# Six small loads issued from ScalarE's queue instead of SyncE's, in a gated cross-attention and routed FFN block

## The chip, the cores and the metric

One Trainium2 chip, eight cores. Each core computes 256 of the 2048 tokens; no core waits for another. The time is that of the device in microseconds, taken on the slowest core. Two runs of the kernel before gave 78.66 and 79.89 us, median 79.27. A profiled run also lists the span of every core, from its first to its last instruction.

## The reference, cut to what matters

```
x: (4, 512, 1024)   ctx: (4, 64, 1024)   all float32
n  = layernorm(x)
Q  = n @ Wq.T + bq            K = ctx @ Wk.T + bk
x1 = x + tanh(g_xattn) * softmax(Q @ K.T / 32) @ ctx
m  = layernorm(x1)
routing = softmax(m @ gate_w.T)                      # 8 experts
s_in, s_out = routing @ in_scale, routing @ out_scale
y  = x1 + tanh(g_ffn) * ((m * s_in) @ sign(W).T * s_out + bias)
```

The small inputs are the two gates (one number each), bq and bk (1024 each) and gate_w (8 x 1024). The large ones are Wq, Wk and W (4 MB each).

## The kernel before

Each core has 64 rows of context, of one batch, and two tiles of 128 tokens. The program is written by hand for each engine, with semaphores between them, so every queue runs in the order of its text.

**Stage K.** Wk is read in eight chunks of 128 rows (wk 0 to wk 7, the last in two halves). Each chunk but those used whole is split into a rounded high part (ScalarE, `round_high`, line 490) and the remainder (VectorE, `subtract_high`, line 654), and TensorE sums both parts against the turned context (`products`, line 903). Before that, TensorE turns the context (line 888), ScalarE and VectorE split it (`ctxT_split`, lines 482 and 639), and TensorE runs ten warming products on constants (line 879), five ahead of the turning and five behind it. The key bias is added as one more product (line 916), from rows that GpSimd rounds (lines 444 to 448) once it has zeroed their places and they have landed. K is turned in line 929.

**Stage Q.** The same with Wq against K: what comes out is K times Wq, which the scores use with the raw tokens. Between the chunks stand the statistics of the tokens, the query bias (ScalarE line 520, VectorE line 702), tanh of the gates (line 521) and the turning of the gate rows (line 947). The four semaphore counts concerned are `small_loaded` (48: two gates and bq), `gw_loaded`, `bk_loaded` and `bk_zero`.

**Scores and FFN.** From about 45 us on: scores, softmax, attention, routing, and two FFN products per tile (line 1089) against sign(W), which ScalarE makes (lines 583, 588) from W in the place of Wk.

**Loads.** All are issued from SyncE (SP), in this order: ctx, wk 0, a wait for GpSimd's first zeros (`bk_zero`), the key bias twice, wk 1 to wk 4, the two gates, wk 5 to wk 7, wq 0 and 1, two halves of the first token tile, bq, the gate rows, wq 2, the input scales, wq 3 to wq 7, the rest, and, once K is done, W. A gate is one number spread over 128 partitions; the query bias is 128 rows of 8 numbers. Except for a table load, ScalarE's program begins with the wait for the turned context in line 481.

Of the kernel before, what the change touches and what calls it, by code (L numbers as in the profile page):

```python
# [19 lines left out]
def gated_cross_attention_and_routed_ffn(nc, x_rows, ctx_rows, g_xattn, g_ffn, wq_rows, bq_cols, wk_cols, bk,  # L20
# [12 lines left out]
    P = 128  # L33
# [10 lines left out]
    GRP = 32  # L44
# [27 lines left out]
    with ctx:  # L72
        def sb(name, shape, dt=f32):
            return ctx.enter_context(nc.sbuf_tensor(name, shape, dt))

        def sem(name):
            return ctx.enter_context(nc.semaphore(name))
# [17 lines left out]
        bqT = sb("bqT", [P, CH])  # L95
        bq_split = sb("bq_split", [P, CH, 2], f32r)
        bk_raw = sb("bk_raw", [GRP + 1, D])
# [6 lines left out]
        gw = sb("gw", [E, D])  # L104
# [7 lines left out]
        gates = sb("gates", [P, 2])  # L112
# [70 lines left out]
        def input_steps(t, c):  # L183

            return t * len(input_pieces[0]) + 1 + sum(c >= last for _, last, _ in input_pieces[t])
# [11 lines left out]
        gw_loaded = sem("gw_loaded")  # L197
        scale_loaded = [sem(f"scale_loaded{n}") for n in range(2)]
        small_loaded = sem("small_loaded")
        bias_loaded = sem("bias_loaded")  # L200
        bk_loaded = sem("bk_loaded")
# [12 lines left out]
        bk_zero = sem("bk_zero")  # L214
# [87 lines left out]
        def half(h):  # L302
            return slice(h * H, (h + 1) * H)

        def chunks(h):
            return slice(h * HC, (h + 1) * HC)
# [4 lines left out]
        def turned(b):  # L311

            return b[:, 0:HC * NC].rearrange("p (c n) -> p c n", n=NC)
# [36 lines left out]
        @block.sync  # L350
        def _(sp):
            def load_halves(dst, src, loaded):

                for h in range(2):
                    sp.dma_start(dst[:, CH - 1, half(h)], src[(CH - 1) * P:, half(h)]).then_inc(loaded[CH - 1 + h], 16)

            def load_x(t, h):
                sp.dma_start(x_sb[:, t, half(h)], x_rows[t * P:(t + 1) * P, half(h)]).then_inc(x_loaded[2 * t + h], 16)

            def load_scales(n, src):  # L360
                for g in range(4):
                    sp.dma_start(scale_raw[g * GRP:g * GRP + E, n, :], src).then_inc(scale_loaded[n], 16)

            sp.dma_start(ctx_sb[HI, :], ctx_rows).then_inc(ctx_loaded, 16)
            for c in range(CH - 1):
                sp.dma_start(wk_sb[:, c, :], wk_cols[c * P:(c + 1) * P, :]).then_inc(wk_loaded[c], 16)  # L366
                if c == 0:
                    sp.wait_ge(bk_zero, 1)
                    for row in (0, GRP):
                        sp.dma_start(bk_raw[row:row + 1, :], bk.rearrange("(a n) -> a n", a=1)).then_inc(bk_loaded, 16)  # L370
                if c == 4:
                    for n, gate in enumerate((g_xattn, g_ffn)):
                        sp.dma_start(gates[:, n:n + 1], gate.rearrange("(a n) -> a n", a=1).to_broadcast([P, 1])).then_inc(small_loaded, 16)
            load_halves(wk_sb, wk_cols, wk_loaded)
            sp.wait_ge(scale_zero, 1)
            for c in range(CH - 1):
                sp.dma_start(wq_sb[:, c, :], wq_rows[c * P:(c + 1) * P, :]).then_inc(wq_loaded[c], 16)
                if c == 1:
                    load_x(0, 0)
                    load_x(0, 1)  # L380
                    sp.dma_start(bqT[:, :], bq_cols).then_inc(small_loaded, 16)
                    sp.dma_start(gw[:, :], gate_w).then_inc(gw_loaded, 16)
                if c == 2:
                    load_scales(0, in_scale)
            load_halves(wq_sb, wq_rows, wq_loaded)
            load_x(1, 0)
            load_scales(1, out_scale)
            load_x(1, 1)

            sp.wait_ge(k_made, len(PARTS))  # L390
            for c in range(CH):
                sp.dma_start(w_raw[:, c, :], w_cols[c * P:(c + 1) * P, :]).then_inc(w_loaded[c], 16)
            sp.dma_start(bias_wide[:, :], ffn_bias.rearrange("(a n) -> a n", a=1).to_broadcast([P, D])).then_inc(bias_loaded, 16)

            parts = [(t, *part[1:]) for t in range(NT) for part in ffn_parts[t]]
            for i, (t, first, width) in enumerate(parts):
                sp.wait_ge(y_ready, i + 1)
                sp.dma_start(y_rows[t * P:(t + 1) * P, first:first + width], y_sb[:, t, first:first + width]).then_inc(y_stored, 16)
            sp.wait_ge(y_stored, 16 * len(parts))
# [77 lines left out]

        @block.scalar
        def _(act):
            for h in range(2):  # L480
                act.wait_ge(ctxT_made, h + 1)
                nc.scalar.activation(ctxT_split[:, chunks(h), 0, :], turned(bank[2 + h]), ACT.Copy).then_inc(ctxT_hi_ready, 1)
# [137 lines left out]
        def _(dve):  # L620
# [28 lines left out]
            def subtract_high(w, c):  # L649

                hi, lo = place(w, c)
                for q, (src, cols, _) in enumerate(chunk_parts(w, c)):
                    dve.wait_ge(w_hi_ready, split_steps(w, c, q))
                    nc.vector.tensor_tensor(lo[:, cols], src, hi[:, cols].bitcast(f32), ALU.subtract).then_inc(w_lo_ready, 1)  # L654
# [536 lines left out]
```

## Time and profile before

| | us |
|---|---|
| median of two runs | 79.27 |
| the profiled execution | 79.22 |
| its span on the slowest core (7) | 77.4 |
| spans of all cores | 74.4 to 77.4 |
| PE busy | 64.6 (83%) |
| DVE busy | 54.7 (71%) |
| ACT busy | 40.6 (52%) |
| POOL busy | 34.5 (45%) |

All times of the profile are from the slowest core unless another is named, in us from its first instruction. PE is TensorE, DVE VectorE, ACT ScalarE, POOL GpSimd, SP SyncE; PEld is TensorE's loading of weights. SPq is the issue of a DMA from SyncE. "Idle before" names the time that an engine stood still ahead of an instruction, and what ended it. The granted clock is the share of TensorE's full clock that it was given. The DMA share is the mean busy share of the core's 16 DMA engines; it can read slightly over 1.

### The profile page before, as it was taken

To read this page: it belongs to the slowest core of one execution; us is meant where nothing else is said; L and a number is where in the kernel's file an instruction comes from. 1 tells how busy PE (TensorE), PEld (TensorE's weight loads), DVE (VectorE), ACT (ScalarE), POOL (GpSimd) and SP (SyncE) were. 2 spreads that over 40 slices of the span, in tenths; PEclk is the share of its full clock that TensorE was granted. 3 is DMA by queue.
4 is the path that set the end of the run, shared out by engine and by line. 5 is a ranking of instruction groups with operands and counts; after the bars stand their busy time and mean duration, and the time that the engine had idled before them with its cause. 6 is when DMAs were issued, how large, how long until landed. Compare 5 with 4: busy or idle time off the path is not lost.

```text
span 77.4 us, 1193 instructions; the slowest of 8 cores (74.4 to 77.4 us)
## 1 busy us (share of the span) xinstructions
PE 64.6 (83%) x351; PEld 49.5 (64%) x351; DVE 54.7 (71%) x131; ACT 40.6 (52%) x82; POOL 34.5 (45%) x28
## 2 busy tenths in 40 slices
PE   2929977633799999995799999999999999999930
PEld 1134545522674996793576789788678778889920
DVE  4107937809970337999999998995969896897640
ACT  6009058255720089575392388779898893260000
POOL 6933999996000004999306997020002797000000
PEclk9999999999555799999999999999999999999999
DMA  0899898289999999999999999841000000015321
GB/s 0 193 260 220 231 294 269 62 350 382 352 301 302 318 265 354 359 322 306 253 374 400 381 320 292 243 169 47 19 0 0 0 0 0 8 48 220 137 70 68
DMA packets 5849, 15.84 MB, mean 205 GB/s; under 512 B 1098, under 2 KB 1354, under 8 KB 5844
## 3 DMA queue, kind: packets, MB, share of 16 engines
q1 hardware_dynamic: 5844, 15.78, 64.8%
q8 instruction: 3, 0.05, 0.3%
q14 instruction: 2, 0.02, 0.2%
HBM read 14.73 MB, written 1.05 MB: 204 GB/s over the span
## 4 chain that ended last, share of the span: by engine, by line
PE 49%; DVE 24%; DMA 15%; ACT 3%; SPq 2%; POOL 2%; issue 1%; POOLq 0%
PE bank L1089 20%; DMA wk_sb<-in_wk_cols 15%; DVE signT L654 11%; PE bank L903 8%; PE bank L1010 5%; DVE xc L681 3%; ACT signT L490 3%; PE bank L1066 2%; PE bank L1055 2%; DVE st L624 2%; SPq L366 2%; PE bank L916 1%; PE bank L958 1%; DVE aT_lo L654 1%; DVE aT_hi L654 1%
## 5 line engine op out<-in xcount | busy, mean ns | idle before, releaser
L433 POOL TENSOR_SCALAR scale_split<-scale_raw,low_rows 128x1024 fp32r<-128x1024 f32 x2 | 6.8, 3399 | 15.3 <-DMA scale_raw<-in_in_scale 11.4
L903 PE MATMUL bank<-signT,ctxT_split 128*128 128x256 f32 (+1 forms) x30 | 7.2, 364 | 4.7 <-DVE signT L654 2.9
L654 DVE TENSOR_TENSOR signT<-wk_sb,signT 128x1024 fp32r<-128x1024 f32 (+2 forms) x7 | 7.7, 1129 | 3.8 <-ACT signT L490 3.8
L1089 PE MATMUL bank<-signT,aT_hi 128*128 128x512 f32 (+1 forms) x40 | 9.9, 356 | 0.0
L1089 PE MATMUL bank<-signT,aT_lo 128*128 128x512 f32 (+1 forms) x40 | 9.8, 354 | 0.0
L903 PEld LDWEIGHTS bank<-signT,ctxT_split 128*128 128x128 f32 x30 | 5.3, 211 | 6.4 <-DVE signT L654 3.5
L490 ACT ACTIVATE signT<-wk_sb 128x1024 fp32r<-128x1024 f32 (+2 forms) x7 | 5.6, 811 | 5.3 <-DMA wk_sb<-in_wk_cols 5.2
L1089 PEld LDWEIGHTS bank<-signT,aT_hi 128*128 128x128 f32 x40 | 6.5, 188 | 1.3 <-issue 0.2
L1089 PEld LDWEIGHTS bank<-signT,aT_lo 128*128 128x128 f32 x40 | 6.5, 188 | 0.9
L583 ACT ACTIVATE signT<-wk_sb 128x512 fp32r<-128x512 f32 x12 | 7.0, 623 | 0.0
L654 DVE TENSOR_TENSOR signT<-wq_sb,signT 128x1024 fp32r<-128x1024 f32 (+2 forms) x7 | 6.4, 955 | 0.7 <-ACT signT L490 0.7
L879 PE MATMUL bank<-filler 128*128 128x512 bf16 x10 | 4.6, 629 | 1.4 <-DVE filler L631 1.4
L438 POOL TENSOR_TENSOR scale_split<-scale_raw,scale_split 128x1024 fp32r<-128x1024 f32 x2 | 5.7, 2840 | 0.2
L418 POOL TENSOR_TENSOR rstd<-var,neg_half 128x1 f32<-128x1 f32 x2 | 1.1, 548 | 10.4 <-DVE var L776 10.4
L903 PE MATMUL bank<-signT,kT_split 128*128 128x256 f32 (+1 forms) x28 | 5.6, 336 | 0.0
L476 POOL TENSOR_TENSOR wq_sb<-xc,bias_wide 128x1024 f32<-128x1024 f32 x2 | 4.8, 2406 | 1.2 <-DVE bias_wide L817 1.1
L490 ACT ACTIVATE signT<-wq_sb 128x1024 fp32r<-128x1024 f32 (+2 forms) x7 | 4.9, 747 | 0.6 <-DMA wq_sb<-in_wq_rows 0.6
L903 PEld LDWEIGHTS bank<-signT,kT_split 128*128 128x128 f32 x28 | 4.4, 188 | 0.9 <-DVE signT L654 0.3
L1010 PE MATMUL bank<-kqgT,xcT 128*128 128x136 f32 x32 | 4.4, 282 | 0.0
L1010 PEld LDWEIGHTS bank<-kqgT,xcT 128*128 128x128 f32 x32 | 4.1, 190 | 0.2
L903 PE MATMUL bank<-wk_sb,ctxT_split 128*128 128x512 f32 (+1 forms) x8 | 4.2, 655 | 0.0
L452 POOL TENSOR_SCALAR ctx_sb<-ctx_sb,stats_ctx 128x1024 f32<-128x1024 f32 x1 | 3.9, 3857 | 0.1
(151 smaller groups left out, 141.0 us busy)
## 6 DMA issues: line engine op xcount, KB each, us to landing
wk_sb<-in_w_cols SPq DMA_DIRECT2D x8, 512.0 KB, 17.6
wk_sb<-in_wk_cols SPq DMA_DIRECT2D x7, 512.0 KB, 8.9
wq_sb<-in_wq_rows SPq DMA_DIRECT2D x7, 512.0 KB, 15.0
x_sb<-in_x_rows SPq DMA_DIRECT2D x4, 256.0 KB, 15.0
out_y<-wq_sb SPq DMA_DIRECT2D x3, 256.0 KB, 2.4
wk_sb<-in_wk_cols SPq DMA_DIRECT2D x2, 256.0 KB, 12.6
wq_sb<-in_wq_rows SPq DMA_DIRECT2D x2, 256.0 KB, 16.4
bias_wide<-in_ffn_bias SPq DMA_DIRECT2D x1, 512.0 KB, 20.1
```

The source lines that it names most:

```text
L433: nc.gpsimd.tensor_scalar(scale_split[:, n, :], scale_raw[:, n, :], low_rows[:, 0:1], None, ALU.mult).then_inc(scale_hi, 1)
L438: nc.gpsimd.tensor_tensor(scale_split[:, n, :], scale_raw[:, n, :], scale_split[:, n, :].bitcast(f32), ALU.subtract).then_inc(scale_ready, 1)
L452: nc.gpsimd.tensor_scalar(ctx_sb[:, :], ctx_sb[:, :], stats_ctx[:, 0:1], None, ALU.subtract).then_inc(cc_ready, 1)
L476: nc.gpsimd.tensor_tensor(x1b[:, t, :], xc[:, t, :], bias_wide[:, :], ALU.add).then_inc(x1b_ready, 1)
L490: nc.scalar.activation(place(w, c)[0][:, cols], src, ACT.Copy).then_inc(w_hi_ready, 1)
L583: nc.scalar.activation(signT[:, c, half(h)], w_raw[:, c, half(h)], ACT.Sign).then_inc(sign_ready, 1)
L654: nc.vector.tensor_tensor(lo[:, cols], src, hi[:, cols].bitcast(f32), ALU.subtract).then_inc(w_lo_ready, 1)
L681: nc.vector.tensor_scalar(xc[:, t, half(0)], x_sb[:, t, half(0)], stats_x[:, t, 0:1], None, ALU.subtract).then_inc(xc_first, 1)
L879: nc.tensor.matmul(bank[b][:, :], filler[:, 0:P], filler[:, :], start=True, stop=True)
L903: last = nc.tensor.matmul(bank[BANKS[w][q]][:, 0:cols.stop - cols.start], stationary.rearrange("p a n -> p (a n)"), moving[:, cols], start ...
L1010: last = nc.tensor.matmul(small(t)[:, 0:SW], xcT[:, t, c, :], kqgT[:, c, :], start=(c == 0), stop=(c == CH - 1))
L1089: last = nc.tensor.matmul(b[:, 0:width], (aT_hi, aT_lo)[i][:, t, c, :], signT[:, c, first:first + width], start=(c == 0 and i == 0), stop= ...
```

## The change

The loads of the two gates, the query bias, the gate rows and the key bias leave SyncE's program and become the first six DMA issues of ScalarE's, in that order; the wait for GpSimd's zeros goes along with the key bias. Semaphores, sizes and what waits for them stay as they are.

```diff
--- before.py
+++ after.py
@@ -364,13 +364,6 @@
             sp.dma_start(ctx_sb[HI, :], ctx_rows).then_inc(ctx_loaded, 16)
             for c in range(CH - 1):
                 sp.dma_start(wk_sb[:, c, :], wk_cols[c * P:(c + 1) * P, :]).then_inc(wk_loaded[c], 16)
-                if c == 0:
-                    sp.wait_ge(bk_zero, 1)
-                    for row in (0, GRP):
-                        sp.dma_start(bk_raw[row:row + 1, :], bk.rearrange("(a n) -> a n", a=1)).then_inc(bk_loaded, 16)
-                if c == 4:
-                    for n, gate in enumerate((g_xattn, g_ffn)):
-                        sp.dma_start(gates[:, n:n + 1], gate.rearrange("(a n) -> a n", a=1).to_broadcast([P, 1])).then_inc(small_loaded, 16)
             load_halves(wk_sb, wk_cols, wk_loaded)
             sp.wait_ge(scale_zero, 1)
             for c in range(CH - 1):
@@ -378,8 +371,6 @@
                 if c == 1:
                     load_x(0, 0)
                     load_x(0, 1)
-                    sp.dma_start(bqT[:, :], bq_cols).then_inc(small_loaded, 16)
-                    sp.dma_start(gw[:, :], gate_w).then_inc(gw_loaded, 16)
                 if c == 2:
                     load_scales(0, in_scale)
             load_halves(wq_sb, wq_rows, wq_loaded)
@@ -477,6 +468,13 @@
 
         @block.scalar
         def _(act):
+            for n, gate in enumerate((g_xattn, g_ffn)):
+                act.dma_start(gates[:, n:n + 1], gate.rearrange("(a n) -> a n", a=1).to_broadcast([P, 1])).then_inc(small_loaded, 16)
+            act.dma_start(bqT[:, :], bq_cols).then_inc(small_loaded, 16)
+            act.dma_start(gw[:, :], gate_w).then_inc(gw_loaded, 16)
+            act.wait_ge(bk_zero, 1)
+            for row in (0, GRP):
+                act.dma_start(bk_raw[row:row + 1, :], bk.rearrange("(a n) -> a n", a=1)).then_inc(bk_loaded, 16)
             for h in range(2):
                 act.wait_ge(ctxT_made, h + 1)
                 nc.scalar.activation(ctxT_split[:, chunks(h), 0, :], turned(bank[2 + h]), ACT.Copy).then_inc(ctxT_hi_ready, 1)
```

## Rows read from the trace of the kernel before

**Rows 1.** Spans of the cores: us, mean granted TensorE clock.

```profile
core 1: 74.4 us, clock 0.977
...
core 5: 76.5 us, clock 0.976
...
core 7: 77.4 us, clock 0.954
```

**Rows 2.** The page, chain that ended last, summed by line.

```profile
PE bank L1089 20%; DMA wk_sb<-in_wk_cols 15%; DVE signT L654 11%; PE bank L903 8%; PE bank L1010 5%; DVE xc L681 3%; ACT signT L490 3%; PE bank L1066 2%; PE bank L1055 2%; DVE st L624 2%; SPq L366 2%; PE bank L916 1%; PE bank L958 1%; DVE aT_lo L654 1%; DVE aT_hi L654 1%
```

**Rows 3.** The chain in order of time: start us, us, what.

```profile
4.40 11.74 DMA wk_sb<-in_wk_cols
```

**Rows 4.** ScalarE's timeline: start us, us, engine, line, operation [idle before, releaser].

```profile
0.72 1.28 ACT L482 ACT_TABLE_LOAD   x1 [0.72 <-PEq L1184]
5.93 0.81 ACT L482 ACTIVATE ctxT_split<-bank 128x256 fp32r<-128x256 f32 x2 [3.93 <-PE bank L888]
...
12.88 1.06 ACT L490 ACTIVATE signT<-wk_sb 128x1024 fp32r<-128x1024 f32 x1 [0.29 <-DMA wk_sb<-in_wk_cols]
16.16 1.06 ACT L490 ACTIVATE signT<-wk_sb 128x1024 fp32r<-128x1024 f32 x1 [2.23 <-DMA wk_sb<-in_wk_cols]
17.99 1.06 ACT L490 ACTIVATE aT_hi<-wk_sb 128x1024 fp32r<-128x1024 f32 x1 [0.77 <-DMA wk_sb<-in_wk_cols]
...
29.64 0.22 ACT L520 ACTIVATE bq_split<-bqT 128x8 fp32r<-128x8 f32 x1
```

**Rows 5.** Stretches of core 7, then 12 to 16 us of core 5.

```profile
core 7: us, PE busy (x) PEld busy (x) DVE busy (x) ACT busy (x) POOL busy (x), PEclk, DMA share, GB/s
2.00:12.00 10.00, 7.74 (x27) 3.74 (x24) 4.43 (x10) 3.35 (x6) 7.27 (x10) 1.00 0.97 245
12.00:16.00 4.00, 3.09 (x15) 2.37 (x15) 2.75 (x3) 1.65 (x2) 3.93 (x2) 1.00 0.48 156
16.00:26.00 10.00, 7.02 (x19) 4.83 (x19) 5.45 (x6) 4.10 (x6) 2.53 (x2) 0.66 1.03 350
...
core 5: us, PE busy (x) PEld busy (x) DVE busy (x) ACT busy (x) POOL busy (x), PEclk, DMA share, GB/s
12.00:16.00 4.00, 3.21 (x16) 2.39 (x17) 3.05 (x3) 2.95 (x3) 3.93 (x2) 1.00 0.63 215
```

**Rows 6.** SyncE's DMA issues in order of time: start us, us.

```profile
2.38 0.64 SPq L370 DMA_DIRECT2D bk_raw<-in_bk  x2
...
4.87 0.57 SPq L373 DMA_DIRECT2D gates<-in_g_xattn  x1
5.49 0.87 SPq L373 DMA_DIRECT2D gates<-in_g_ffn  x1
...
14.02 0.85 SPq L381 DMA_DIRECT2D bqT<-in_bq_cols  x1
14.91 0.59 SPq L382 DMA_DIRECT2D gw<-in_gate_w  x1
```

**Rows 7.** DMA issues: queue, size, median us from issue to landing.

```profile
gates<-in_g_xattn SPq DMA_DIRECT2D x1, 0.5 KB, 11.2
gates<-in_g_ffn SPq DMA_DIRECT2D x1, 0.5 KB, 11.4
```

**Rows 8.** Timeline of core 7, VectorE and TensorE.

```profile
6.35 0.85 DVE L639 TENSOR_TENSOR ctxT_split<-bank,ctxT_split 128x256 fp32r<-128x256 f32 x2 [4.20 <-ACT ctxT_split L482]
...
8.36 2.14 PE L903 MATMUL bank<-wk_sb,ctxT_split 128*128 128x512 f32 x6
...
27.17 1.89 PE L929 MATMUL bank<-pairs,rows_sb 128*128 128x64 f32 x16
```

**Rows 9.** Costliest groups: busy us, mean ns | idle before them.

```profile
L433 POOL TENSOR_SCALAR scale_split<-scale_raw,low_rows 128x1024 fp32r<-128x1024 f32 x2 | 6.8, 3399 | 15.3 <-DMA scale_raw<-in_in_scale 11.4
...
L583 ACT ACTIVATE signT<-wk_sb 128x512 fp32r<-128x512 f32 x12 | 7.0, 623 | 0.0
```

**Rows 10.** Timeline of core 1, TensorE.

```profile
23.05 1.22 PE L929 MATMUL bank<-pairs,rows_sb 128*128 128x64 f32 x10
```

## The prediction

> **What bounds the kernel now.** I first read the spans of the cores: the slowest is core 7 with 77.4 us, the next core 5 with 76.5, the fastest core 1 with 74.4 [rows 1]. The metric is the slowest core, so core 7 is followed, with core 5 as the next limit. The chain that ended last, summed by line, has TensorE's FFN products (line 1089) first, the load of wk_sb second with 15%, and VectorE's weight split (line 654) third [rows 2]. Put in order of time, that load is one piece, from 4.40 us for 11.74 us, to 16.14 us [rows 3]: the fifth weight chunk, wk 4. Before 16 us nothing else on the chain costs much; behind it compute engines follow without a long gap.
>
> ScalarE's timeline shows this arrival from the other side. The pass over wk 3 starts at 12.88, that over wk 4 only at 16.16 after 2.23 us of idling on its DMA, that over wk 5 at 17.99 after another 0.77 [rows 4]. ctx and wk 0 to wk 4 are 0.26 + 5 x 0.52 = 2.9 MB; at the 245 GB/s that the DMA engines move from 2 us on [rows 5] they would be there at 2 + 11.8 = 13.8 us.
>
> Then I ask what the 16 DMA engines did in that gap. From 2 to 12 us they are busy for 0.97 of the time, from 16 to 26 for 1.03, but from 12 to 16 for 0.48, at 156 GB/s against 350 afterwards [rows 5]. So 4 x (1 - 0.48) = **2.08 us** of the whole load stream is lost there, with work for more than 10 us already queued. Core 5 loses 4 x 0.37 = 1.48 us in the same stretch [rows 5]. SyncE's timeline tells what lies at this place in the queue: behind wk 4 it issues the two gate loads, at 4.87 and 5.49 [rows 6], which land 11.2 and 11.4 us later, at 16.07 and 16.89 [rows 7]. Each spreads one 4-byte number over 128 partitions. In place and time the hole is that of the gates; that they cause it, and by waiting rather than by work, is my inference: 1 KB in all is no work for 16 engines.
>
> **The change, part by part.**
>
> *The gates leave SP's queue.* If their waiting no longer holds up the descriptors of wk behind them, wk 4 and all that follows land up to 2.08 us earlier on core 7. ScalarE's pass over wk 3 ends at 12.88 + 1.06 = 13.94, so it is ready for a chunk that lands at 14.06. Next late would then be wk 5, whose remaining wait was 0.77 us, and it moves with the stream. Bounds for this term: 0 (the hole moves with the gates and lies ahead of everything) and 2.08. I take 2.08, as the row of the hole itself is the nearest one.
>
> *The rest of the small loads leaves SP.* SP's issues of the key bias (0.64 us, two), the gates (0.57 and 0.87), the query bias (0.85) and the gate rows (0.59) go [rows 6], 3.52 us in all, and the wait for POOL's zeros ahead of the key bias with them. SP issues wk 1 to wk 3 about 1 us earlier, wk 5 to 7 and wq and x 2.5 us and more. Landings follow 6 us and more behind the issue there, since the DMA engines are the limit: busy 0.97 of 2 to 12 us [rows 5], so earlier issue can fill at most 0.03 x 10 = 0.3 us. Taken as 0, cover: the queued transfers. If the hole shrinks only partly, this term does not grow. The wq, x and scale loads all sit behind, and gain what the stream gains.
>
> *ScalarE gets six issues ahead of its work.* By SP's durations 3.52 us, and five gaps of 0.05 us (4.87 + 0.57 to 5.49): 3.8 us. It also waits for POOL's first zeros, which SP had by 2.38 [rows 6]; ScalarE reaches that wait near 3.8, so it costs nothing. Behind these stand the table load of 1.28 us, and then the first copy of ctxT at 5.93 [rows 4]. 0.72 + 3.8 + 1.28 = 5.8: just in time on core 7. If each issue took the longest of these, 0.92 with its gap, it would be 0.72 + 5.5 + 1.28 = 7.5, late by 1.6. Cover: VectorE ends its part of ctxT at 7.20 while TensorE, behind warming products, starts on wk 0 at 8.36 [rows 8], 1.16 us later. So the cost is 0, at worst 0.4 us in the first products, and those have the arrival of wk 4 ahead of them to catch up. If that cover were gone, ctxT would be delayed one for one. Who waits for ScalarE here: VectorE's low part of ctxT, its statistics of ctx, and POOL's centring behind them. I take 0.
>
> *The key bias lands at another time.* It is issued near 4.0 instead of 2.38, but on a queue with little ahead. POOL casts it and then centres ctx; TensorE wants it only after wk 5. Between 1.6 us later and 2 us earlier; taken as 0, with POOL's later wait for the scale loads, 15.3 us in two parts, as cover [rows 9].
>
> *The query bias and gate rows come early.* The query bias is issued at 14.02 and read by ScalarE at 29.64, 15.6 us later [rows 4, 6]; with the 11.4 us to landing of the gates [rows 7] some 4 us are slack. Worth nothing now, but if the K stage moves up by 3 us this would have been the next wait, and it is removed too.
>
> *Does the gain reach the end?* The K stage's turned products run on core 7 at 27.17 [rows 8]. The signs of the FFN weights never idle before any of their 12 pieces [rows 9], and those loads also move up with the stream. The stretch from 27 us to the end is compute, chained one behind the other, so I let the gain through whole.
>
> Sum by core: core 7 77.4 - 2.08 = 75.3; core 5 76.5 - 1.48 = 75.0. The slowest is at 75.3. The profiled execution took 79.22 us with a span of 77.4, so 1.8 us lie around the span, and it stands 0.05 us under the median 79.27 of the two runs. 75.3 + 1.8 = **77.1 us**.
>
> **The rivals.**
>
> *A. The hole moves with the gates (nothing gained).* All queues use the same 16 DMA engines. If each engine stands still while it waits for its 4-byte reads, whoever asked, then the same 2.08 us lie at the start: ctx and wk 0 to wk 3 come 2 us later and wk 4 as before. For it: the hole shows engines idle with queued work. Against it: the 4-byte packets lie in the same queue as that work, so the trace cannot tell a waiting queue from a waiting engine. The time is 79.2 us. The Trainium skill, "DMA: Bandwidth & Descriptors", section "Issuing engines are not separate DMA queues", says that issuing from several engines saves only the sequencer's time for the issue; by that rule the sum would be 79.2. The same page, section "Queues, rings and completion order", has each DMA engine alternate between the queues that hold work for it, which speaks for the forecast. No row here shows two queues side by side, so neither is settled.
>
> *B. The hole goes and the TensorE clock holds.* From 16 to 26 us core 7 is granted 0.66 on average [rows 5], that is, it spends most of it at 1.2 GHz, after a stretch with little for TensorE to do. On core 1 the K stage runs at full clock and turns at 23.05 [rows 10], 4.1 us ahead of core 7's 27.17, with a span 3.0 us shorter [rows 1]. 2.1 of these could be the hole, the rest clock. With an even supply of chunks, TensorE's idle gap is shorter. But all eight cores must keep the clock, and the next ones are at 75.0 by the sum. If core 7 gains 2.0 of the 4.1 by the clock and the next ones half of that, the slowest is near 75.0 - 1.0 = 74.0 to 74.3, and the time 76.0 us.
>
> *C. The start gets worse.* The gates come first in ScalarE's program, so their packets and the 128 short ones of the query bias reach each DMA engine together with ctx. If the engines stall on them, the hole of 2.08 us is not hidden, and it delays ctx; TensorE's warming products stand behind ctx in its program, so its first product slides by up to the same 2.1 us, to 10.4, and the load stream may not recover since the bias and gate loads add a second hole. Priced at half of the first for half of the packets (8 per engine against 16, from 128 against 256 partitions), that is 1.0 us, and a clock dip at a busier place up to 0.9, the part of the 3.0 us between the spans of cores 7 and 1 [rows 1] that the hole's 2.1 leaves. Together 79.2 + 1.9 = 81.1 us. It decides once ScalarE's first copy of ctxT comes later than 5.93 + 1.16 = 7.1 us [rows 4, 8]. Against it: at the start no queued work stands behind the gates on their own queue, and ctx has its descriptors out as early as they have.
>
> *D. The change does not do what it says.* ScalarE could hang behind SP in making descriptors and hand its loads over late. SP's issues last 0.5 to 0.9 us with a lightly filled queue; the biases then land still well before use. That ends as A or C.
>
> **How the numbers follow.** Forecast 77.1: 0.42 (between 76.3 and 78.0, by a hole that closes by 1.2 to 2.1 us and a little clock). A: 0.30. B: 0.15. C: 0.13. The two runs differ by 1.2 us, so 2%, 1.6 us, is about what a measurement of this kernel tells from no change. Faster by over 2% means under 77.7: all of B and three quarters of the forecast case, 0.15 + 0.32 = 0.47. Slower by over 2% means over 80.9: most of C, 0.10. Within 2%: 0.43. The range reaches from within B, 75.4, through A with its scatter, to 79.9; it leaves out C and the lower edge of B.
>
> **What would show it.** Right: no stretch between 10 and 18 us with a DMA share under 0.8; ScalarE's passes over wk 3, wk 4 and wk 5 about 1.5 us apart; K's turned products near 25 us on core 7; the gates landing before 6 us. ScalarE's first copy still by 6 us shows that the six issues are covered. Wrong, case A: ctx lands near 7 us and wk 4 still near 16. Case C: TensorE's first product after 10 us and a longer stage K. B: a granted clock of 1.0 through 16 to 26 us. The forecast would also be wrong if wk landed earlier but the Q stage then waited for wq or x, which would give the gain back before 44 us.

## The result: slower by 3.5%

The changed kernel takes 82.17 us (median of 11 runs) against 79.40 us before (10 runs on the same chip). The ratio is 1.035, with a 95% interval of 1.021 to 1.049. The forecast was 77.1 us. The profiled execution of the changed kernel took 81.74 us with a span of 79.9 us on its slowest core, so 1.8 us lie around the span, as before. Some executions of each of these kernels run longer while one half of the chip gets a lower clock: the medians include them, the ratios and intervals leave them out.

The lines below come from the changed kernel, whose line numbers are smaller by 2 in most engines' programs and by 9 in GpSimd's. First its cores (span, granted clock), beside [rows 1]:

```profile
core 0: 76.8 us, clock 0.956
core 1: 79.9 us, clock 0.955
core 2: 79.8 us, clock 0.936
...
core 5: 79.6 us, clock 0.974
...
core 7: 78.7 us, clock 0.935
```

The slowest are now cores 1, 2 and 5, and core 0 is 3 us faster. That spread turns out to be a measurement in itself. Next, stretches of core 1, to be held against [rows 5]:

```profile
core 1: us, PE busy (x) PEld busy (x) DVE busy (x) ACT busy (x) POOL busy (x), PEclk, DMA share, GB/s
2.00:8.00 6.00, 3.40 (x15) 1.51 (x13) 0.68 (x3) 2.17 (x4) 2.55 (x6) 1.00 0.54 65
8.00:12.00 4.00, 3.53 (x8) 1.40 (x7) 2.61 (x7) 0.94 (x1) 0.00 (x0) 1.00 0.98 361
12.00:16.00 4.00, 1.41 (x7) 0.76 (x5) 1.59 (x1) 2.12 (x2) 1.91 (x3) 1.00 1.02 336
16.00:26.00 10.00, 7.43 (x28) 6.21 (x29) 10.00 (x7) 5.17 (x7) 9.75 (x4) 0.66 1.02 318
```

The hole at 12 to 16 us is gone: the DMA share is 1.02 there, where core 7 had 0.48 before. But there is a larger one at the start: 0.54 and **65 GB/s for six whole microseconds**. At the 361 GB/s of the next stretch, those six microseconds move what 1.1 us could. The other cores moved 66 to 134 GB/s in them, and before, all eight cores moved 224 to 252. This is core 1 before:

```profile
core 1: us, PE busy (x) PEld busy (x) DVE busy (x) ACT busy (x) POOL busy (x), PEclk, DMA share, GB/s
2.00:8.00 6.00, 5.44 (x19) 2.49 (x17) 2.72 (x7) 1.83 (x4) 3.59 (x8) 1.00 0.92 236
```

The loads that were issued in the first microseconds of core 1 (size, us from issue to landing):

```profile
ctx_sb<-in_ctx_rows SPq DMA_DIRECT2D x1, 256.0 KB, 5.5
...
gates<-in_g_xattn ACTq DMA_DIRECT2D x1, 0.5 KB, 2.7
gates<-in_g_ffn ACTq DMA_DIRECT2D x1, 0.5 KB, 7.1
```

The gates take 2.7 and 7.1 us to land. Nearly all bytes of this stretch are those of ctx and wk, which stand in SyncE's queue, and they are held up although the gates stand in ScalarE's. So it is not the queue of the gates alone that stands still but the DMA engines behind both queues. ctx took 5.5 us here against 3.5 on core 1 before, but that delay is not evidence for the gates: without them it is there too, with 5.4 us on core 1 (run 6 below).

The timeline of core 1 shows what came of ScalarE's six issues (ACTq is ScalarE's queue) and what came after:

```profile
2.81 2.85 ACTq L477 DMA_DIRECT2D bk_raw<-in_bk  x2
...
5.69 1.28 ACT L480 ACT_TABLE_LOAD   x1 [5.69 <-issue]
...
7.05 0.81 ACT L480 ACTIVATE ctxT_split<-bank 128x256 fp32r<-128x256 f32 x2
...
10.15 2.55 PE L901 MATMUL bank<-wk_sb,ctxT_split 128*128 128x512 f32 x6 [0.47 <-DMA wk_sb<-in_wk_cols]
...
13.94 0.28 POOL L435 CAST bk_rows<-bk_rows_raw 33x128 fp32r<-33x128 f32 x1 [9.38 <-DMA bk_raw<-in_bk]
```

The two key bias issues, 0.64 us together on SyncE [rows 6], took 2.85 us here (2.04 to 2.85 on six cores, 0.64 on cores 0 and 4). The table load ends at 6.97, the first copy of ctxT starts at 7.05, TensorE's first product at 10.15 when wk 0 has landed. The last line is the one that matters most: GpSimd's first step on the key bias starts at **13.94 us**. It had waited 9.4 us for its DMA, against 2.5 us on core 7 before.

From there on GpSimd and VectorE work on the same stretch of time. Here is core 5:

```profile
13.63 0.28 POOL L435 CAST bk_rows<-bk_rows_raw 33x128 fp32r<-33x128 f32 x1 [9.08 <-DMA bk_raw<-in_bk]
...
14.09 8.43 DVE L652 TENSOR_TENSOR signT<-wk_sb,signT 128x1024 fp32r<-128x1024 f32 x4 [3.47 <-ACT signT L488]
...
15.10 3.21 POOL L439 TENSOR_TENSOR bk_split<-bk_raw,bk_split 1x1024 fp32r<-1x1024 f32 x1
...
18.42 4.76 POOL L443 TENSOR_SCALAR ctx_sb<-ctx_sb,stats_ctx 128x1024 f32<-128x1024 f32 x1
...
24.63 2.68 POOL L447 TENSOR_TENSOR ctx_split<-ctx_sb,ctx_split 64x1024 fp32r<-64x1024 f32 x1
25.02 3.52 DVE L652 TENSOR_TENSOR signT<-wk_sb,signT 128x512 fp32r<-128x512 f32 x3
```

Four VectorE passes over wk take 8.43 us, 2.1 us each on average (2.0, 3.2, 1.2 and 2.1 in turn); such a pass takes 1.2 us when GpSimd is quiet. GpSimd's long step takes 4.76 us, and 2.85 in run 10 below, where it lies ahead of VectorE's passes. The three short passes at 25.02 take 3.52 us, against 1.35 on core 7 before: the first of them ends only after GpSimd's last step has ended at 27.31. On core 1 the seven passes that write signT sum to 11.9 us, with 7.7 us on core 7 before:

```profile
L652 DVE TENSOR_TENSOR signT<-wk_sb,signT 128x1024 fp32r<-128x1024 f32 (+2 forms) x7 | 11.9, 1757 | 3.7 <-ACT signT L488 3.7
```

K is turned there (line 927) at

```profile
29.49 1.89 PE L927 MATMUL bank<-pairs,rows_sb 128*128 128x64 f32 x16
```

against 23.05 us on core 1 before [rows 10] and 27.17 on core 7 [rows 8]. Core 0, where the key bias landed earlier, has both events four microseconds earlier:

```profile
9.90 0.28 POOL L435 CAST bk_rows<-bk_rows_raw 33x128 fp32r<-33x128 f32 x1 [5.35 <-DMA bk_raw<-in_bk]
...
25.73 3.17 PE L927 MATMUL bank<-pairs,rows_sb 128*128 128x64 f32 x16
```

From GpSimd's first key bias step to the turning of K it is 15.55 us on core 1 and 15.83 on core 0. On the other six cores it is 15.56, 15.55, 15.83, 15.55, 15.57 and 15.54. The wk chunks of these cores landed up to 3 us apart, and from ScalarE's pass over wk 5 to the turning of K it is 8.6 to 10.3 us, while the distance to GpSimd's start is the same within 0.3 us. **In the changed kernel the end of stage K follows GpSimd's start, on every core.** The late weights alone fit less well: the pass over wk 5 starts at 16.8 to 19.2 us before and at 16.8 to 20.1 after, 0.7 us later on average over the cores, but K is turned 2.8 us later. That GpSimd's late start is the cause, and not only a companion of late loads, is for the experiments to show.

### The profile page after: what moved, and what is told of

Its sections match the earlier page's. It is cut to its first block, busy times and chain, and to the rows that moved or that the text cites. A ratio compares the mean times of both kernels' runs of the same rounds, so it can differ in the third digit from the quotient of the medians.

```text
span 79.9 us, 1193 instructions; the slowest of 8 cores (76.8 to 79.9 us)
## 1 busy us (share of the span) xinstructions
PE 64.1 (80%) x351; PEld 49.2 (62%) x351; DVE 59.9 (75%) x131; ACT 40.7 (51%) x82; POOL 37.9 (47%) x28
## 4 chain that ended last, share of the span: by engine, by line
PE 42%; DVE 35%; DMA 14%; ACT 3%; SPq 1%; issue 1%
DVE signT L652 21%; PE bank L1087 19%; DMA wk_sb<-in_wk_cols 14%; PE bank L1008 5%; PE bank L901 4%; DVE aT_lo L652 3%; DVE xc L679 3%; DVE aT_hi L652 3%; ACT signT L488 3%; PE bank L1064 2%; PE bank L1053 2%; DVE st L622 2%; PE bank L956 1%; PE bank L1001 1%; PE bank L935 1%; PE bank L1041 1%
## 5 line engine op out<-in xcount | busy, mean ns | idle before, releaser
L652 DVE TENSOR_TENSOR signT<-wk_sb,signT 128x1024 fp32r<-128x1024 f32 (+2 forms) x7 | 11.9, 1757 | 3.7 <-ACT signT L488 3.7
L901 PE MATMUL bank<-signT,ctxT_split 128*128 128x256 f32 (+1 forms) x30 | 8.0, 416 | 5.8 <-DVE signT L652 4.0
L424 POOL TENSOR_SCALAR scale_split<-scale_raw,low_rows 128x1024 fp32r<-128x1024 f32 x2 | 8.1, 4037 | 6.7 <-DMA scale_raw<-in_in_scale 4.4
L901 PEld LDWEIGHTS bank<-signT,ctxT_split 128*128 128x128 f32 x30 | 6.2, 257 | 7.5 <-DVE signT L652 4.7
L409 POOL TENSOR_TENSOR rstd<-var,neg_half 128x1 f32<-128x1 f32 x2 | 1.1, 548 | 10.5 <-DVE var L774 10.5
L637 DVE TENSOR_TENSOR ctxT_split<-bank,ctxT_split 128x256 fp32r<-128x256 f32 x2 | 0.8, 424 | 5.3 <-ACT ctxT_split L480 5.3
L443 POOL TENSOR_SCALAR ctx_sb<-ctx_sb,stats_ctx 128x1024 f32<-128x1024 f32 x1 | 4.8, 4757 | 0.1
```

The lines of the kernel that those rows point to most:

```text
L424: nc.gpsimd.tensor_scalar(scale_split[:, n, :], scale_raw[:, n, :], low_rows[:, 0:1], None, ALU.mult).then_inc(scale_hi, 1)
L443: nc.gpsimd.tensor_scalar(ctx_sb[:, :], ctx_sb[:, :], stats_ctx[:, 0:1], None, ALU.subtract).then_inc(cc_ready, 1)
L901: last = nc.tensor.matmul(bank[BANKS[w][q]][:, 0:cols.stop - cols.start], stationary.rearrange("p a n -> p (a n)"), moving[:, cols], start ...
```

## The experiments

Four theories were put to the test. Theory 1: the gates' 4-byte reads stop all DMA engines, wherever they are issued. Theory 2: the late key bias puts GpSimd beside VectorE. Theory 3: ScalarE starts late. Theory 4, formed after the first eight runs, joins 1 and 2. The lines of GpSimd and the others are from the slowest or a typical core, which is named. Ratios are to the kernel before on the same chip; the runs were spread over several chips, so ratios of different runs are compared with less certainty than their intervals alone say.

| run | ratio | 95% interval |
|---|---|---|
| the change | 1.035 | 1.021 to 1.049 |
| 1, gates alone to ScalarE | 1.005 | 0.997 to 1.013 |
| 2, the other four loads alone | 0.993 | 0.985 to 1.001 |
| 3, the change, key bias back | 1.007 | 0.998 to 1.016 |
| 4, before, gates not loaded | 0.970 | 0.954 to 0.986 |
| 5, the change, GpSimd reordered | 1.078 | 1.057 to 1.100 |
| 6, the change, gates not loaded | 0.987 | 0.980 to 0.993 |
| 7, before, key bias late | 1.011 | 0.987 to 1.034 |
| 8, before, gates read once | 0.993 | 0.983 to 1.002 |
| 9, the change, key bias first | none | too few comparable runs |
| 10, the change, key bias not loaded | 1.012 | 1.001 to 1.023 |
| 11, as 8, five rounds | 0.982 | 0.975 to 0.990 |

**Run 1, the gates alone.**

```diff
-                if c == 4:
-                    for n, gate in enumerate((g_xattn, g_ffn)):
-                        sp.dma_start(gates[:, n:n + 1], ...)
 def _(act):
+            for n, gate in enumerate((g_xattn, g_ffn)):
+                act.dma_start(gates[:, n:n + 1], ...)
```

> Only the two gate loads move to the head of ScalarE's queue; the key bias, query bias and gate rows stay in SyncE's. Theory 1 (the DMA engines as a whole stand still while they serve the gates' 4-byte reads, whichever queue holds them): the DMA share falls under 0.4 somewhere between 2 and 8 us, ctx and the first weight chunks land later, and the ratio to the kernel before is 1.015 to 1.04. Theory 2 (what costs is the late key bias, whose GpSimd chain then runs beside VectorE's weight splits): the key bias keeps its place, so the ratio is 0.98 to 1.01. Theory 3 (ScalarE's late start, by its own issues and the table load behind them): two issues end near 1.6 us, so no loss, 0.98 to 1.0.

Core 1, stretches:

```profile
core 1: us, PE busy (x) PEld busy (x) DVE busy (x) ACT busy (x) POOL busy (x), PEclk, DMA share, GB/s
2.00:8.00 6.00, 4.14 (x17) 1.77 (x15) 1.42 (x5) 2.52 (x4) 2.56 (x6) 1.00 0.49 112
12.00:16.00 4.00, 2.23 (x11) 1.74 (x12) 3.80 (x3) 2.28 (x3) 3.90 (x2) 1.00 1.00 312
```

The standstill at the start is there (0.49, 112 GB/s) with nothing but 1 KB of gates on the second queue, and the hole at 12 to 16 us is closed. So the mechanism of theory 1 holds, but its size was wrong: 0.5%, with an interval that holds no change, not 1.5 to 4. What is lost at the start is, by the total time, nearly what is won back at 12 us. This is the rival "the hole moves", which alone gives no change.

**Run 2, the other four loads alone.**

```diff
-                    sp.dma_start(bk_raw[row:row + 1, :], ...)   # behind wk 0, twice
-                    sp.dma_start(bqT[:, :], bq_cols)
-                    sp.dma_start(gw[:, :], gate_w)
 def _(act):
+            act.dma_start(bqT[:, :], bq_cols)
+            act.dma_start(gw[:, :], gate_w)
+            act.wait_ge(bk_zero, 1)
+            act.dma_start(bk_raw[row:row + 1, :], ...)          # twice
```

> The query bias, gate rows and key bias move to ScalarE's queue; the gates stay in SyncE's behind wk 4. Theory 1 (gates' reads stop the engines): no stretch of low DMA share before 10 us beyond the old one at 12 to 16 us; ratio 0.99 to 1.005. Theory 2 (late key bias against VectorE): the key bias lands after 10 us and VectorE's splits of wk take over 1.5 us each on average; ratio 1.015 to 1.03. If the key bias lands by 7 us, theory 2 expects no change here.

```profile
core 7: us, PE busy (x) PEld busy (x) DVE busy (x) ACT busy (x) POOL busy (x), PEclk, DMA share, GB/s
2.00:8.00 6.00, 5.09 (x18) 1.82 (x15) 2.45 (x7) 3.11 (x4) 2.55 (x6) 1.00 0.91 248
12.00:16.00 4.00, 2.15 (x11) 1.60 (x11) 2.37 (x2) 2.12 (x2) 3.90 (x2) 1.00 0.73 234
```

Core 7 moves 248 GB/s from 2 to 8 us: the query bias, in 128 packets of 32 bytes on the second queue, leaves no such standstill (on four cores ctx is turned at 6.0 to 6.3 us all the same, as in the changed kernel, and not at 4.2 to 5.2 as before). The key bias landed at 7.5 to 10.0 us, between the two cases that the expectation had named, and the old hole stays. No measurable change.

**Run 3, the change with the key bias back in SyncE's queue** behind wk 0.

> The changed kernel with the key bias back at its old place in SyncE's queue; gates, query bias and gate rows stay ahead on ScalarE's. Theory 1: the standstill from 2 to 8 us stays and so does most of the loss, 1.02 to 1.035. Theory 2: GpSimd's chain starts when the key bias lands; if that is near 10 us instead of 13.9, some 1 us of the loss comes back, 1.01 to 1.02; if it is near 7, all of it.

The latest start of GpSimd is that of core 1:

```profile
12.56 0.28 POOL L439 CAST bk_rows<-bk_rows_raw 33x128 fp32r<-33x128 f32 x1 [8.01 <-DMA bk_raw<-in_bk]
```

GpSimd started on the key bias at 7.9 to 12.6 us: the key bias stood in SyncE's queue and was held up there too, since the standstill is one of the engines. The interval holds no change and rules out the 1.02 to 1.035 that theory 1 expected; theory 2 had 1.01 to 1.02 for a start near 10 us. Against the change's 1.035 this is a gain of 2.8 points, give or take 1.7, with the gates still at the head of ScalarE's queue. So most of the loss hangs on where the key bias stands.

**Run 4, the kernel before without the gate loads.**

```diff
-                        sp.dma_start(gates[:, n:n + 1], ...).then_inc(small_loaded, 16)
+            nc.vector.memset(gates[:, :], 1.0).then_inc(small_loaded, 32)
```

> The kernel before without the two gate loads: VectorE sets the gates to 1.0, so their values are not read from memory. Measures what the gates' loads cost where they stood. Theory 1: the DMA share between 12 and 16 us rises from 0.5 to 0.65 to over 0.9, wk 4 to wk 7 land 1.3 to 2 us earlier, and the ratio is 0.97 to 0.985. A rival (the hole at 12 to 16 us has another cause, such as the order of packets or the memory): it stays, and the ratio is 0.995 to 1.005.

```profile
core 7: us, PE busy (x) PEld busy (x) DVE busy (x) ACT busy (x) POOL busy (x), PEclk, DMA share, GB/s
2.00:8.00 6.00, 5.15 (x19) 2.42 (x17) 2.44 (x7) 1.83 (x4) 4.46 (x9) 1.00 0.99 259
12.00:16.00 4.00, 3.11 (x16) 2.53 (x17) 4.00 (x4) 2.27 (x3) 3.85 (x3) 1.00 0.99 322
```

0.99 and 322 GB/s from 12 to 16 us on core 7, 0.48 and 156 in [rows 5]. The two loads of 0.5 KB cost 3.0% of the kernel, or 2.4 us (1.1 to 3.7 by the interval), where they stood. That confirms the first step of the prediction, which had 2.08 us for it.

**Run 5, GpSimd's steps reordered in the changed kernel**: the context steps (centring, splitting) ahead of the key bias steps.

> The changed kernel, with GpSimd's key bias steps behind its context steps instead of ahead. The start of the loads stays as in the changed kernel. Theory 2 (GpSimd, started late by the key bias, keeps VectorE from its port, and K ends 15.6 us after GpSimd's first key bias step on every core): GpSimd's work begins near 10.6 instead of 13.7 us on the slow cores, K is turned 1.5 to 3 us earlier than the 29.3 of the changed kernel there, ratio to the kernel before 1.00 to 1.02. Theory 1 alone (only the late weights count): K is turned as late as in the changed kernel, ratio 1.03 to 1.04.

It is far slower, and the reason is a new wait (who waited for whom: us, times, longest), on core 7:

```profile
PE bank L914 <- POOL bk_split L446: 3.1, 1, 3.1
```

TensorE's bias product stands in the middle of its sum, so it waited 3.1 us for GpSimd, and a lower clock followed. On the four cores on which K had turned at 29.2 to 29.5 us in the changed kernel (1, 2, 5 and 7) it turned at 28.1, 27.4, 28.2 and 31.2; on cores 0, 3 and 4 it turned 2.4 to 4.8 us later than there. The edit took away one wait and made another, so it does not decide on theory 2.

**Run 6, the changed kernel without the gate loads.**

> The changed kernel without the two gate loads (VectorE sets the gates to 1.0, so their values are not read). The other four loads stay ahead on ScalarE's queue. Theory 1 (the gates' 4-byte reads stop all 16 DMA engines): no stretch under 150 GB/s after 2 us, the key bias lands before 9 us, and the ratio is 0.965 to 0.985, like the kernel before without gates. Rival (any load on a second queue at the start costs): the stall stays in part and the ratio is 1.00 to 1.02.

```profile
core 5: us, PE busy (x) PEld busy (x) DVE busy (x) ACT busy (x) POOL busy (x), PEclk, DMA share, GB/s
2.00:8.00 6.00, 3.61 (x16) 1.51 (x14) 0.89 (x3) 2.37 (x4) 2.55 (x6) 1.00 0.96 227
```

Core 5 has no standstill (0.96, 227 GB/s), as theory 1 wants, and the ratio is 0.987, just above the range that it had written, and above the 0.970 of run 4. The timeline shows the difference:

```profile
9.22 0.28 POOL L435 CAST bk_rows<-bk_rows_raw 33x128 fp32r<-33x128 f32 x1 [4.67 <-DMA bk_raw<-in_bk]
...
10.40 7.70 DVE L651 TENSOR_TENSOR signT<-wk_sb,signT 128x1024 fp32r<-128x1024 f32 x4
...
20.22 2.68 POOL L447 TENSOR_TENSOR ctx_split<-ctx_sb,ctx_split 64x1024 fp32r<-64x1024 f32 x1
...
24.78 3.26 PE L926 MATMUL bank<-pairs,rows_sb 128*128 128x64 f32 x16
```

Four VectorE passes take 7.70 us, GpSimd's last step ends at 22.90, and K is turned at 24.78, which is 15.56 us after GpSimd's start at 9.22. All eight cores lie between 15.5 and 15.9. So with the load stream undisturbed the end of K follows GpSimd's start in the same way. Here GpSimd and ScalarE's pass over wk 1 start within 0.1 us of each other on this core (9.22 and 9.17); in run 4 GpSimd was 1.3 to 3.0 us ahead. The price of the four loads in ScalarE's queue without gates is 0.987 - 0.970 = 1.7%, or 1.3 us, but the two intervals overlap, so this price is an estimate that is not clear of zero.

**Run 7, the kernel before with a late key bias**, issued from SyncE behind wk 4.

```diff
-                if c == 0:
+                if c == 4:
                     sp.wait_ge(bk_zero, 1)
                     for row in (0, GRP):
                         sp.dma_start(bk_raw[row:row + 1, :], ...)
```

> The kernel before with the key bias issued from SyncE behind wk 4, ahead of the gates, instead of behind wk 0. No load moves ahead of ctx, so the start is that of the kernel before. Theory 2 alone at work: the key bias lands between 12.5 and 15 us, K is turned 15.6 us after GpSimd starts on it, 28 to 30 us, VectorE's splits of wk take over 1.5 us on average, and the ratio is 1.02 to 1.04. If only the early standstill counts (theory 1): 0.99 to 1.005.

```profile
13.74 0.87 POOL L444 CAST bk_rows<-bk_rows_raw 33x128 fp32r<-33x128 f32 x1 [9.18 <-DMA bk_raw<-in_bk]
...
21.72 1.35 DVE L654 TENSOR_TENSOR signT<-wk_sb,signT 128x512 fp32r<-128x512 f32 x3
...
24.18 2.37 POOL L456 TENSOR_TENSOR ctx_split<-ctx_sb,ctx_split 64x1024 fp32r<-64x1024 f32 x1
...
27.00 1.89 PE L929 MATMUL bank<-pairs,rows_sb 128*128 128x64 f32 x16
```

Theory 2 as it stood falls. The key bias lands as late as in the change (GpSimd starts at 13.4 to 15.7 us), but K is turned only 10.5 to 13.7 us later, and VectorE's passes that write signT take 1.0 to 1.2 us on average. VectorE was on its third of nine passes when GpSimd began, and its last ends at 23.07, before GpSimd's last starts at 24.18. A late key bias alone does not do it; the interval is too wide to put a price on it. What it takes is that both engines **start together**, or GpSimd first, and that GpSimd's start is late: in runs 1 and 6 it starts at 7.2 to 11.2 us, up to 3 us ahead of VectorE, K is turned 15.5 to 15.9 us behind it on 14 of the 16 cores, and the ratios are 1.005 and 0.987.

**Run 9, the changed kernel with the key bias first** in ScalarE's queue, then query bias, gate rows, gates.

> The changed kernel with its six issues in reverse groups: key bias first (behind the wait for GpSimd's zeros), then query bias and gate rows, gates last. Theory 4 (two terms: the gates' reads stop the DMA engines wherever they stand, and GpSimd's chain costs when it starts together with VectorE's first split of wk, since the two then alternate): the key bias lands by 7 us, well ahead of wk 1, so GpSimd is through its key bias steps first and VectorE's splits of wk take 7 to 8.5 us in all on most cores; the standstill of the DMA engines remains, only later; ratio 1.00 to 1.015. Theory 1 alone (standstill at the start explains all of the 3.5%): 1.025 to 1.04.

```profile
2.38 0.75 ACTq L473 DMA_DIRECT2D bk_raw<-in_bk  x2
...
4.28 0.57 ACTq L477 DMA_DIRECT2D gates<-in_g_xattn  x1
...
10.23 0.28 POOL L435 CAST bk_rows<-bk_rows_raw 33x128 fp32r<-33x128 f32 x1 [5.68 <-DMA bk_raw<-in_bk]
```

On core 1 the key bias is issued at 2.38, but GpSimd starts at 10.23; over the cores it lands at 8.4 to 10.1 us, not by 7. This part of the expectation missed. The gates' standstill now lies near 12 us (119 to 246 GB/s from 12 to 14 us on four cores) and the chunk stream up to wk 1 is as early as in the kernel before. The median of its four runs is 79.35 us (78.56 to 80.37) against 79.54 for the kernel before on this chip, and all four are shorter than the shortest of the changed kernel, 80.62 on another chip. So the loss seems to be gone, though without an interval; K is turned 15.6 to 16.5 us after GpSimd's start. By the medians, the order of six issues in one queue is worth nearly 3 us here.

**Run 10, the changed kernel without the key bias loads.**

```diff
-            act.wait_ge(bk_zero, 1)
-            for row in (0, GRP):
-                act.dma_start(bk_raw[row:row + 1, :], ...)
-            pool.wait_ge(bk_loaded, 32)
```

> The changed kernel without the key bias loads: its rows stay at zero and GpSimd does not wait for them, so GpSimd starts its key bias steps near 4.6 us and its context steps once VectorE has the mean. The gates, query bias and gate rows stay at the head of ScalarE's queue, so the standstill of the load stream stays. Theory 4: GpSimd starts on the context near 10.6 us instead of 18.5; K is turned at 24.5 to 27 us on the slow cores instead of 29.3, ratio 1.00 to 1.015. If only late weights count (theory 1): K turned as in the changed kernel, ratio 1.03 to 1.04.

On core 5:

```profile
10.32 2.85 POOL L442 TENSOR_SCALAR ctx_sb<-ctx_sb,stats_ctx 128x1024 f32<-128x1024 f32 x1 [1.88 <-DVE cc_sb L641]
...
13.28 7.66 DVE L648 TENSOR_TENSOR signT<-wk_sb,signT 128x1024 fp32r<-128x1024 f32 x4 [3.14 <-ACT signT L484]
...
14.35 3.23 POOL L446 TENSOR_TENSOR ctx_split<-ctx_sb,ctx_split 64x1024 fp32r<-64x1024 f32 x1
...
27.69 1.89 PE L923 MATMUL bank<-pairs,rows_sb 128*128 128x64 f32 x16
```

GpSimd is through with everything at 17.6 us. The two engines still collide: VectorE's first four passes take 7.66 us, since GpSimd's last two steps lie beside them, but its short passes are free again. K is turned at 24.6 to 27.9 us, not all as early as expected, and the ratio is 1.012, within the expected range. The gates and their standstill are still there. So of the 3.5%, 2.3 points (1.9 us), give or take 1.8, hang on the key bias, in agreement with the 2.8 of run 3, and 1.2 points remain. That those belong to the late load stream is likely and not shown. What delays K on core 5 and 7 to 27.7 and 27.9 is not a step of GpSimd that is still running; core 7 ended its VectorE passes at 23.3 and then TensorE worked mostly at the lower clock, 1.2 GHz (granted 0.53 from 20 to 24 us, 0.61 from 24 to 28).

**Runs 8 and 11, each gate read once.** The kernel before, with two reads of 4 bytes into one partition at the same place of SyncE's queue. TensorE spreads them, and tanh comes later.

```diff
-  sp.dma_start(gates[:, n:n + 1], gate.rearrange("(a n) -> a n", a=1).to_broadcast([P, 1]))
+  sp.dma_start(gates[0:1, n:n + 1], gate.rearrange("(a n) -> a n", a=1))
...
+  nc.tensor.matmul(bank[4][:, TURNED:TURNED + 2], ones[:, :], gates[:, :], start=True, stop=True)
...
-  nc.scalar.activation(tgates[:, :], gates[:, :], ACT.Tanh)
+  nc.scalar.activation(tgates[:, :], bank[4][:, TURNED:TURNED + 2], ACT.Tanh)
```

> The kernel before with each gate read once, into one partition (one 4-byte read each instead of 128), at the same place of SyncE's queue; TensorE spreads both over the partitions with a product of ones, and tanh is taken from its result later. Theory 1: no hole in the DMA share at 12 to 16 us, ratio 0.965 to 0.985, as without the loads. Rival (the reach to the small tensor costs, not the number of reads): the hole stays, ratio 0.99 to 1.005.

> The kernel before with each gate read once and spread by TensorE, timed again in five rounds, since the first interval (0.983 to 1.002) holds both sides of no change. Theory 1 gives 0.975 to 0.99: the hole is gone in its trace, and what is not regained against the kernel without gate loads (0.970) would be the later tanh. No effect: 0.995 to 1.005.

```profile
core 7: us, PE busy (x) PEld busy (x) DVE busy (x) ACT busy (x) POOL busy (x), PEclk, DMA share, GB/s
...
12.00:16.00 4.00, 2.68 (x15) 1.87 (x13) 3.53 (x3) 2.91 (x3) 3.85 (x3) 1.00 1.00 306
```

The hole is gone on core 7 (1.00 at 12 to 16 us). It was thus the 256 short reads in place of 2, and not the reach for a small tensor. The first timing, 0.993, could not tell it from no change and missed the range of theory 1; the second gives 0.982 (0.975 to 0.990), 77.91 us. By the second interval this version **beats the kernel before**, and so the changed one too.

## Why the prediction was wrong

*The hole at 12 to 16 us is the gates'.* Right, and its size too as far as the interval says: 2.08 us were forecast, 2.4 us measured (1.1 to 3.7, run 4).

*The hole does not follow the gates to the other queue.* Wrong, and this is the first step that failed. I had it as 2.08 us gained, with rival A (nothing gained) as the lower end. The change shows ctx and wk in SyncE's queue held up by packets in ScalarE's, and run 1 shows it with the gates alone. The Trainium skill, "DMA: Bandwidth & Descriptors", section "Issuing engines are not separate DMA queues", says that issuing from several engines saves only issue time; the trace agrees, and for the gates alone the outcome is the 1.005 of run 1, where the step had 2.08 us to gain. The same page's rule in "Queues, rings and completion order", that each DMA engine alternates between the queues that hold work for it, I had read in favour of the forecast. It did not help here: SyncE's loads moved 112 GB/s in run 1 against 236 on core 1 before.

*ScalarE gets its six issues done in time.* Right in its effect, wrong in its size: on core 1 the last issue ended at 5.66 us instead of 4.5, as the two key bias issues took 2.85. The first copy of ctxT came 0.1 us behind the end of the table load, and TensorE's first product waited for wk 0, not for it. So theory 3 is not needed.

*The key bias lands at another time: taken as 0.* This is the second step that failed, and the one that made the kernel slower: with the key bias back in SyncE's queue 2.8 of the 3.5 points are gone (run 3), without its loads 2.3 (run 10). The bounds were 2 us earlier to 1.6 us later; on core 1 GpSimd started 7.0 us later (13.94 against 6.90 before, a number that was in the trace but not in my rows). And the cover was the wrong one. I looked for who waits for the key bias, found TensorE late and GpSimd idle later on, and stopped. I did not ask what GpSimd's work (11.2 us on core 7 before, 13.3 on core 1 in the changed kernel) would lie beside. Before, on core 7, it began at 7.04, nearly four microseconds ahead of VectorE's first pass at 10.86; now both begin near 14 us on the slow cores, and the steps of one lengthen those of the other. The Trainium skill, "SBUF — State Buffer", section "Who interferes with whom", says that a VectorE instruction with two SBUF inputs contends with a GpSimd instruction that reads SBUF, and that whichever starts first blocks the other. The passes of 2.1 us on average, 1.2 when GpSimd is quiet, agree with it.

*The gain reaches the end.* The step itself held: K turned at 29.49 on core 1 and the span was 79.9, 50.4 us later; on core 7 before it was 50.2.

*Rival B, the clock holds.* It did not come: from 16 to 26 us core 1 was granted 0.66. Its premise was also misread: [rows 5] show TensorE busy for 3.09 of 4 us from 12 to 16, as much as in the stretch before, and not with little to do.

*Rival C, the start gets worse.* It had the right sign, 81.1 us, and its place for TensorE's first product, 10.4 us, is near the 9.6 to 10.15 measured. The sign that it named for itself, a first copy of ctxT after 7.1 us, just failed to come (7.05 on core 1). Its price was built from a second hole by the query bias, of which run 2 shows nothing, and a clock dip, which no run isolates. So its 81.1 us is near the 82.17 in part by luck: the interplay of GpSimd and VectorE is not in it.

One way to divide the loss, from ratios to the kernel before and at 79.4 us, is this. Taking the gates out of their old place gives 2.4 us (run 4). Moving the other four costs 1.3 us on top (run 6 against 4). Adding the gates at the head costs 1.035 - 0.987 = 4.9%, 3.9 us (the change against run 6). The sum is + 2.8 us, the measured loss, but it must be, since each part starts where the one before ends: it checks nothing. Only the first and the last part are clear of zero. The last part is larger than the 1.005 - 0.970 = 3.5% that the gates at the head cost alone (run 1 against 4); that fits a standstill which hits a key bias behind the gates in the same queue, but 4.9 and 3.5 do not differ beyond their intervals. What is clear is this: the halves of the change alone gave 1.005 and 0.993, and both together 1.035, which is 3.7 points more than their sum, give or take 1.8.

**What stays open.** Why 128 reads of one 4-byte number hold a DMA engine at all, and why 2 us where they stood and more at the start: near 3 us by the DMA share (6 x 0.46), 4.3 us by the bytes of core 1 (65 against 236 GB/s for six microseconds). Whether it is the number of the reads, their 4 bytes or that all read the same address was not tried. Also open is how much of the residual 1.2% of run 10 is clock, how much is load and how much is GpSimd's context steps, which still lie beside VectorE's passes, and what a late key bias costs by itself (run 7). Run 5 does not count for or against any theory.

## What to carry to other kernels

Before moving small loads, look at what their descriptors are, not at their bytes: two loads of one number spread over 128 partitions cost 2.4 us here, more than a 512 KB chunk, which is 1.5 us at 350 GB/s. Moving them to another issuing queue moved the hole, so shrink them (one read, spread on chip) instead. And when a load gets a new landing time, follow its consumer to the end and ask which engine that consumer's own work will then lie beside; an engine with idle time is no cover if its work collides with the one that sets the pace.

## What the runs showed of the hardware that I had not expected

- 256 reads of 4 bytes cost the load stream about 2 us in the middle of a queue (DMA share 0.48 for 4 us), and more at the start, where six microseconds passed at 65 GB/s. 128 packets of 32 bytes had no such effect (248 GB/s in run 2).
- Two DMA issues that took 0.64 us on SyncE took 2.04 to 2.85 us on ScalarE on six cores of the changed kernel, but 0.64 us on cores 0 and 4, where the DMA share was as low (0.52 and 0.53). What lengthened them is open.
- Where GpSimd and VectorE started together, 13.3 us of GpSimd's steps and nine VectorE passes lengthened one another, and K was turned 15.5 to 15.9 us after GpSimd's start on all sixteen cores of two kernels (the change and run 6).
- The granted clock from 16 to 26 us was the same 0.66 on the slowest core before (7) and after (1), though on core 1 itself it was 1.00 before. Over the whole execution the eight cores were granted 0.958 before and 0.955 after on average, so the clock explains little of a span that grew by 2.5 us on average.
